# The last expert's output tiles finished one by one and written plainly, with an early load of the exponentials' table

**Profile.** One profiled execution on the slowest core, in us unless ns is written; L12 is line 12 of the kernel. 1 busy time (PEld: TensorE's weight loads), 2 busy tenths in 40 slices (PEclk: granted clock), 3 DMA queues, 4 the chain that ended last, 5 costly groups with the idle time before them and its releaser, 6 DMA issues.

```text
span 865.1 us, 14600 instructions
## 1 busy us (share of the span) xinstructions
PE 824.0 (95%) x5228; PEld 719.4 (83%) x5228; DVE 588.9 (68%) x1292; ACT 387.8 (45%) x717; POOL 322.2 (37%) x247
## 2 busy tenths in 40 slices
PE   8888999999999999999999999999999999999990
PEld 7474858868778688686788899999999999999990
DVE  7587788787788776888877666575656657574340
ACT  3647363373452632635344454454535445453330
POOL 7454103150031320302326306638183663814244
PEclk9999999999999999999999999999999999999996
DMA  8441411324004222031033523333444333321111
GB/s 266 128 122 28 123 37 42 84 50 121 14 25 121 51 65 69 25 99 37 1 122 97 170 71 98 85 99 61 110 98 101 83 87 101 60 62 20 19 19 19
DMA packets 93601, 66.86 MB, mean 77 GB/s; under 512 B 54726, under 2 KB 80508, under 8 KB 93544
## 3 DMA queue, kind: packets, MB, share of 16 engines
q1 hardware_dynamic: 39288, 54.27, 22.0%
q0 software_dynamic: 53088, 10.30, 8.7%
q10 hardware_dynamic: 1168, 1.57, 0.7%
HBM read 37.38 MB, written 14.27 MB: 60 GB/s over the span
## 4 chain that ended last, share of the span: by engine, by line
PE 80%; issue 4%; DVE 3%; ACT 2%; POOL 1%; DVEq 0%; ACTq 0%; POOLq 0%
PE bank L1633 20%; PE bank L1635 20%; PE bank L1634 20%; PE bank L1919 3%; PE bank L1920 2%; PE bank L1921 2%; PE bank L1773 2%; PE bank L1767 2%; DVE row_max L1303 2%; PE bank L1734 2%; ACT float_data L1123 1%; PE bank L1961 1%; PE bank L1866 1%; PE bank L1945 1%; PE bank L1640 1%
## 5 line engine op out<-in xcount | busy, mean ns | idle before, releaser
L1633 PE MATMUL bank<-split_operands 128*128 128x366 f32 (+4 forms) x1104 | 364.0, 330 | 1.6 <-POOL split_operands L940 0.9
L1635 PE MATMUL bank<-split_operands 128*128 128x366 f32 (+4 forms) x1104 | 359.5, 326 | 0.0
L1634 PE MATMUL bank<-split_operands 128*128 128x366 f32 (+4 forms) x1104 | 359.4, 326 | 0.0
L1633 PEld LDWEIGHTS bank<-split_operands 128*128 128x128 f32 (+1 forms) x1104 | 205.8, 186 | 17.2 <-issue 5.9
L1635 PEld LDWEIGHTS bank<-split_operands 128*128 128x128 f32 (+1 forms) x1104 | 205.5, 186 | 10.4
L1634 PEld LDWEIGHTS bank<-split_operands 128*128 128x128 f32 (+1 forms) x1104 | 205.9, 187 | 8.3
L1039 POOL DMA_INDIRECT out<-float_data,scatter_now x42 | 125.7, 2992 | 185.8 <-DVE float_data L1596 97.6
L1616 DVE TENSOR_TENSOR hidden<-bank,float_data 128x366 f32<-128x366 f32 x112 | 60.5, 540 | 114.0 <-PE bank L1635 114.0
L1222 ACT ACTIVATE float_data<-bank 128x366 f32<-128x366 f32 x112 | 53.5, 478 | 113.6 <-PE bank L1635 110.5
L1219 ACT CAST split_operands<-hidden 128x366 fp32r<-128x366 f32 x112 | 55.7, 497 | 68.3 <-DVE hidden L1616 68.3
L1014 POOL DMA_INDIRECT float_data<-z_scratch,gather_now x42 | 72.9, 1736 | 17.4 <-issue 16.2
(11 more groups left out here) (173 smaller groups left out, 1109.2 us busy)
## 6 DMA issues: line engine op xcount, KB each, us to landing
float_data<-in_L_ffn_W SPq DMA_DIRECT2D x21, 1024.0 KB, 8.7
split_operands<-split_operands SPq DMA_DIRECT2D x88, 128.0 KB, 2.3
float_data<-in_x SPq DMA_DIRECT2D x8, 512.0 KB, 4.4
z_scratch<-float_data SPq DMA_DIRECT2D x8, 512.0 KB, 3.1
out<-float_data SPq DMA_DIRECT2D x7, 512.0 KB, 2.8
split_operands<-split_operands SPq DMA_DIRECT2D x8, 192.0 KB, 3.8
float_data<-in_L_ffn_W1s SPq DMA_DIRECT2D x2, 512.0 KB, 8.8
float_data<-in_L_ffn_W3s SPq DMA_DIRECT2D x2, 512.0 KB, 7.4
```

Of the source, the lines that this page charges most:

```text
L1633: pe.matmul(o, lhs[0], rhs[0], start=first, stop=False)
L1634: pe.matmul(o, lhs[0], rhs[1], start=False, stop=False)
L1635: return pe.matmul(o, lhs[1], rhs[0], start=False, stop=last)
```

**Timings so far.**

| what | before |
|---|---|
| time, median of 3 runs | 865.51 us (865.47 to 865.97) |
| the profiled execution's own time | 866.94 us |
| its span | 865.1 us |
| busy: TensorE (PE) | 824.0 us, 95% |
| busy: VectorE (DVE) | 588.9 us, 68% |
| busy: ScalarE (ACT) | 387.8 us, 45% |
| busy: GpSimd (POOL) | 322.2 us, 37% |
| mean granted TensorE clock | 0.989 |

**Reference program.**

```python
x = x + tanh(g_xattn) * xattn(layernorm(x), ctx, ctx)        # 16 heads of 16, 77 keys, softmax
h = layernorm(x) * ln_g + ln_b
top_vals, top_idx = top_k(h @ Wr, 2);  gates = softmax(top_vals)
xe = rows of h by expert and slot                            # 7 experts x 732 slots
a, b = xe @ W1[e], xe @ W3[e]                                # FF = 1024
ye = (silu(a) * b) @ W2[e]
out = sum over a token's slots of gate * ye  +  shared expert of h
x = x + tanh(g_ffn) * out
```

**Change tried.** In the last expert's second half, the down products of the three row tiles are finished one after another: tile 0 along with the up steps, then tile 1, then tile 2; four more hidden tiles are kept for that in `late`. The rows of `out` that these three tiles will go to are gathered early in that expert, VectorE adds them to the scaled product, and the three indirect DMAs write without addition. In all experts GpSimd waits for each tile by itself rather than for three. Ahead of a block's first exponentials a one-column exponential is put on ScalarE (`exp_table`), after the last Silu. The eight PSUM banks become one tensor, so that one instruction covers two banks: a pair's two exponentials become one, and of a tile's three maxima two become one.

```diff
@@ -168,6 +168,7 @@
     do("residual", b)
     do("stack_maxima", b)
     up(2)
+    do("exp_table", b)
     do("logits", f)
     do("first_scores", b)
     do("logits_T", f)
@@ -209,6 +210,7 @@
     nxt("maxima_T")
     nxt("stack_maxima")
     up(7)
+    nxt("exp_table")
     down(6)
     do("last_hidden", f)
     nxt("first_scores")
@@ -566,6 +569,7 @@
     kbd = ar(101, KD, 8, SK)
     hTs = [ar(130, 2, KD, N), ar(106, 2, KD, N)]
     gT = ar(114, 2, RING, N)
+    late = ar(96, 2, NF - RING, HALF)
     ctx_s = ar(114, 2, KD, B * SK)
     k_s = ar(119, 2, KD, B * SK)
     xe = [ar(130, 2, KD, CAP), ar(96, 2, KD, CAP)]
@@ -617,8 +621,8 @@
     bq, bk, lng, lnb = (small[:, KD * j:KD * (j + 1)] for j in range(4))
     gx, gy = small[:, 8:9], small[:, 9:10]
     wrf = small[:, 10:].rearrange("p (k e) -> p k e", k=KD)
-    tgx = sb("tanh_gate_x", [P, 1])
-    tgf = sb("tanh_gate_f", [P, 1])
+    gates = sb("tanh_gates", [P, 3])
+    tgx, tgf, warm = (gates[:, j:j + 1] for j in range(3))
     passed = sb("all_set", [P, 1])
     nhalf = sb("minus_half", [P, TT])
 
@@ -634,7 +638,8 @@
     sidx = [sb("scatter_now0", [P, NR], I32), sb("scatter_now1", [P, NR], I32)]
     gw = [sb("gates_now0", [P, NR]), sb("gates_now1", [P, NR])]
 
-    bank = [ctx.enter_context(nc.psum_tensor(f"bank{j}", [P, 512], F32)) for j in range(8)]
+    banks = ctx.enter_context(nc.psum_tensor("bank", [P, 8, 512], F32))
+    bank = [banks[:, j] for j in range(8)]
 
     kscr = nc.dram_tensor("k_scratch", (2, D, B * SK), F32).ap()
     zscr = nc.dram_tensor("z_scratch", (T, D), F32).ap()
@@ -669,6 +674,12 @@
         g = Group(b)
         return ar(100 if b.at(NB - 1) else 68, TP, 3, NSL).rearrange("p (c t) k s -> p c t k s", t=g.nt)
 
+    def hidden_at(e, n):
+
+        if e.at(E - 1) and n % NF >= RING and n >= NF:
+            return late[:, :, n % NF - RING]
+        return gT[:, :, n % RING, 0:HALF]
+
     names = """passed consts_loaded small_loaded ctx_loaded wk_loaded wq_loaded stage_loaded0 stage_loaded1 shared_loaded0 shared_loaded1 shared_loaded2 x_loaded0 x_loaded1 ident_ready zeros_ready ones_ready pool_const
     tanh_done wkq_lo wsplit_hi wsplit_lo tbo_ready ctx_hi ctx_lo wr_hi wr_ready kps_ready k_hi k_lo k_stored vps_ready v_ready
     mv_ready rstd_pre rstd_ready xn_ready xb_ready xT_ready xh_ready xl_ready q_ready qh_ready ql_ready
@@ -678,7 +689,7 @@
     a_ready b_ready sil_done gmul_done gh_ready gl_ready acc_ready acc_done out_stored0 out_stored1
     dve_s1 dve_s2 choose_step slot_step table_step r_onehots r_counts counts_read r_totals rexp_done gates_ready r_const
     oh_row oh_column gate_parts oh_val placed place_added tok_next
-    gather_idx gathered0 gathered1 scattered ye_free
+    gather_idx gathered0 gathered1 scattered rows_gathered ye_free
     xeT_ready xe_hi xe_f xe_lo sidx_ready gw_ready""".split()
     sig = {n: sem(n) for n in names}
     stage_loaded = [sig["stage_loaded0"], sig["stage_loaded1"]]
@@ -1028,17 +1039,30 @@
         for c in range(2):
             pool.wait_ge(out_stored[c], 16 * NB // 2 + 16 * c)
 
+        def rows_of_last(e):
+
+            pool.wait_ge(sig["xeT_ready"], E * 2 * KD)
+            apart(pool)
+            for t in range(NR // 2, NR):
+                pool.indirect_dma_start(xg[1][0:RT, t, :], None, out2,
+                                        bass.IndirectOffsetOnAxis(ap=gidx[e.c][0:RT, t:t + 1].bitcast(U32), axis=0))\
+                    .then_inc(sig["rows_gathered"], 16)
+            pool.wait_ge(sig["rows_gathered"], 16 * (NR // 2))
+
         def expert(e):
+            if e.at(E - 1):
+                rows_of_last(e)
             for half in range(2):
                 if half == 1 and has_second_next(e):
                     pool.wait_ge(sig["xeT_ready"], (e.n + 1) * 2 * KD)
                     gather(e.next().next())
-                pool.wait_ge(sig["acc_done"], T // P + (e.n * 2 + half + 1) * (NR // 2))
-                apart(pool)
                 for t in range(half * NR // 2, (half + 1) * NR // 2):
+                    pool.wait_ge(sig["acc_done"], T // P + e.n * NR + t + 1)
+                    apart(pool)
+                    added = half == 1 and e.at(E - 1)
                     pool.indirect_dma_start(out2, bass.IndirectOffsetOnAxis(ap=sidx[e.c][0:RT, t:t + 1].bitcast(U32), axis=0),
                                             ye[0:RT, t, :], None, bounds_check=T - 1, oob_is_err=False,
-                                            compute_op=ALU.add).then_inc(sig["scattered"], 16)
+                                            **({} if added else {"compute_op": ALU.add})).then_inc(sig["scattered"], 16)
 
             pool.wait_ge(sig["scattered"], (e.n + 1) * NR * 16)
             pool.sem_inc(sig["ye_free"], 1)
@@ -1119,13 +1143,16 @@
             act.wait_ge(sig["scores_ready"], b.n * NPAIR + p + 1)
             if p >= 4:
                 act.wait_ge(sig["pv_done"], b.n * NPAIR + (p - 4) // 2 * 2 + 2)
-            for w in range(2):
-                last = act.activation(prob[p % 4][0:SK, w], bank[2 * (p % 2) + w][0:SK, :], ACT.Exp, scale=DH ** -0.5)
-            last.then_inc(sig["exp_done"], 1)
+            act.activation(prob[p % 4][0:SK], banks[0:SK, 2 * (p % 2):2 * (p % 2) + 2], ACT.Exp, scale=DH ** -0.5)\
+               .then_inc(sig["exp_done"], 1)
 
         def first_scores(b):
             for p in range(2):
                 exps(b, p)
+
+        def exp_table(b):
+
+            act.activation(warm[:, :], tgx[:, :], ACT.Exp)
 
         def scores(b, half):
             for p in range(2 + 2 * half, 4 + 4 * half):
@@ -1205,7 +1232,7 @@
                 xe_hi(Turn(0, 0), g)
 
         token_blocks(act, {"context": context, "weights": weights, "bias_keys": bias_keys, "stack_hi": stack_hi, "shared_hi": shared_hi,
-                           "hidden": hidden_hi, "first_scores": first_scores, "scores": scores, "attention_hi": attention_hi,
+                           "hidden": hidden_hi, "first_scores": first_scores, "scores": scores, "exp_table": exp_table, "attention_hi": attention_hi,
                            "transpose_x": transpose_x, "queries_out": queries_out, "maxima_T": maxima_T,
                            "transpose_z": transpose_z, "logits": logits, "up": up, "last_hidden": last_hidden,
                            "gate_exps": gate_exps,
@@ -1216,7 +1243,7 @@
             for n in range(2 * NF + 1):
                 if n >= 1:
                     act.wait_ge(sig["gmul_done"], base + n)
-                    act.copy(gT[:, 0, (n - 1) % RING, 0:HALF], gf[:, (n - 1) % 2, 0:HALF]).then_inc(sig["gh_ready"], 1)
+                    act.copy(hidden_at(e, n - 1)[:, 0], gf[:, (n - 1) % 2, 0:HALF]).then_inc(sig["gh_ready"], 1)
                 if n < 2 * NF:
                     act.wait_ge(sig["a_ready"], base + n + 1)
                     act.activation(sil[n % 2][:, 0:HALF], bank[2 * (n % 2)][:, 0:HALF], ACT.Silu)\
@@ -1299,9 +1326,13 @@
 
         def maxima(b, t):
             dve.wait_ge(sig["m_ready"], b.n * TT + t + 1)
-            for j, (h0, h1) in enumerate(MAX_HEADS):
-                last = dve.tensor_reduce(mx[:, t, h0:h1],
-                                         bank[max_banks(b, t)[j]][:, 0:(h1 - h0) * SK].rearrange("p (h t) -> p h t", t=SK), AX.X, ALU.max)
+            first, _, third = max_banks(b, t)
+            (_, n), (_, h0), (_, h1) = MAX_HEADS
+            n *= SK
+            dve.tensor_reduce(mx[:, t, 0:h0].rearrange("p (j h) -> p j h", j=2),
+                              banks[:, first:first + 2, 0:n].rearrange("p j (h t) -> p j h t", t=SK), AX.X, ALU.max)
+            last = dve.tensor_reduce(mx[:, t, h0:h1], bank[third][:, 0:(h1 - h0) * SK].rearrange("p (h t) -> p h t", t=SK),
+                                     AX.X, ALU.max)
             last.then_inc(sig["m_done"], 1)
             if b.at(0) and t == 0:
                 dve.wait_ge(sig["consts_loaded"], 32)
@@ -1590,11 +1621,18 @@
                 dve.wait_ge(sig["ye_free"], e.n + 1)
                 for c in range(2):
                     dve.wait_ge(out_stored[c], 16 * NB // 2 + 16 * c)
+            added = half == 1 and e.at(E - 1)
+            if added:
+                dve.wait_ge(sig["rows_gathered"], 16 * (NR // 2))
             for t in range(NR // 2):
-                dve.wait_ge(sig["acc_ready"], T // P + (e.n * 2 + half) * (NR // 2) + t + 1)
                 r = half * (NR // 2) + t
-                dve.tensor_scalar(ye[0:RT, r, :], bank[4 + t][0:RT, 0:D], gw[e.c][0:RT, r:r + 1], None, ALU.mult)\
-                   .then_inc(sig["acc_done"], 1)
+                dve.wait_ge(sig["acc_ready"], T // P + e.n * NR + r + 1)
+                if added:
+                    y = dve.scalar_tensor_tensor(out=ye[0:RT, r, :], in0=bank[4 + t][0:RT, 0:D], scalar=gw[e.c][0:RT, r:r + 1],
+                                                 in1=xg[1][0:RT, r, :], op0=ALU.mult, op1=ALU.add)
+                else:
```

(34 more changed lines are left out.)

**Outcome.** New time over old: 0.9887, so faster.

| what | before | after |
|---|---|---|
| time, median | 865.74 us (865.47 to 866.11, 4 runs) | 856.17 us (854.07 to 857.56, 4 runs) |
| ratio after to before | | 0.9887, 95% interval 0.9863 to 0.9911 |
| the profiled execution's own time | 866.94 us | 854.07 us |
| its span | 865.1 us | 852.3 us |
| busy PE | 824.0 us | 822.9 us |

The kernel became 9.6 us faster by the medians and 12.8 us by the spans of the two profiled executions. The profiled execution after is the shortest of its four, so its trace shows the change at its better end.

The account below looks back on a forecast made before the run. TensorE was taken as busy nearly to the end, leaving the tail behind the last matmul and the exponentials' starts to gain from: 865.5 - 8.8 - 2.5 - 1.0 = about 853 us, 849 to 858 in 8 of 10 cases.

Parts of the forecast that it names:

- The tail: Behind the last matmul, at the kernel's end: shorter issue and landing of the last scatters, 8.8 us saved in sum.
- The issue term: GpSimd after the last matmul: plain scatters issue like the gather, last issue ends about 4 us after it, 7.3 us sooner.
- The landing term: After the last scatter's issue: landing without read and addition may give 1.5 us more, an estimate.
- tiles 0 and 1 would be issued largely under tile 2's matmuls: Last expert's end: tile 2 takes 24 matmuls, 2.8 us, covering most issuing of tiles 0 and 1; one scatter stands behind.
- the early load: ScalarE before a block's first exponentials: the 1.28 us table load is hidden in an earlier wait, 2.5 us over the program.
- the merged instructions: Attention: one exponential per pair and one maximum fewer per tile save perhaps 1 us.
- every other period: Attention periods where TensorE still has a down step to run: about 1 us comes free in each from the early load.
- The periods with routing matmuls: Attention periods where routing matmuls hold the scores back: nothing comes free from the early load.
- The way to a slower end: Last expert: gathering after expert 5's scatters delays outputs and reordered down steps make TensorE wait; near 868 us, slower 0.02.

**Why the prediction came out right, and where its terms were off.**

The prediction was 853 us with a range of 849 to 858, and the change measured 856.17 us, inside it. **The main cause is the end of the kernel, where GpSimd's three indirect DMAs stood behind the last matmul: with only the tail part of the change the kernel took 855.96 us against 865.50, 9.5 us less.** The forecast was a gain of 12.5 us; the four runs show 9.6, and four later ones 12.9.

- *The tail, the time behind the last matmul, was predicted to lose 8.8 us and lost 9.97 in the traces (20.74 us before, 10.77 after).* The issue term had the right size: it ends 3.74 us after the last matmul, where about 4 was said, because a plain scatter takes 1.7 us to issue, as a gather does, and one that adds 2.9. The landing term was too small: 1.5 us was the estimate, and the time from the last issue to the end fell by 2.4 (9.45 to 7.03).
- *The prediction said that tiles 0 and 1 would be issued largely under tile 2's matmuls and one scatter would stand behind them.* As a picture this step failed. Of the three plain scatters only tile 0's starts before the last matmul ends (839.57; the others at 841.60 and 843.60, the matmul ends at 841.53), and in the kernel with only the tail part of the change the second starts just 0.23 us before. The tiles came when predicted: VectorE takes up tile 0 3.8 us and tile 1 2.8 us before the last matmul's end. What the step left out is the way from there to the issue, 0.48 us on VectorE and about 1.0 until GpSimd starts, which even a GpSimd that had been idle for 7.83 us let pass (839.57 to 840.58, with the new order and scatters that add).
- *That the issue still ended where predicted is partly luck.* Tile 2's own way, 0.48 and 1.0 and 1.67 us, would end about 3.2 us behind the last matmul, and the queue ahead of it adds 0.5 to that, an estimate from these rows. With scatters that add, the same order left the last scatter about 2.6 us late (it starts at 847.01, VectorE was through with its tile at 843.45). So the plain write is worth more than the order: with the new order and scatters that add the kernel took 861.37 us, with plain scatters in the old order 858.29.
- *The attention was predicted at 2.5 us for the early load and 1.0 for the merged instructions; two traces without a half-clock stretch put both together at 2.56 us (last matmul at 843.36 with the old attention, at 840.80 with the new).* The mechanism was right and the size per period was off. One microsecond was to come free in every other period (over eight periods that would be 4 us; why 2.5 stood in the sum was not said). The stage from the first scores to the last products got 0.63 us shorter in three of them, the merged exponentials included, because the first exponential, once the load was out of its way, waited 0.55 us for the scores. No run has the load without the merged instructions, so how the two share this is open. The periods with routing matmuls, where nothing was expected from the load, gained 0.24. In block 1 the 1.1 us gained turned into a wait for VectorE, 1.78 us instead of 0.57, and was lost.
- *The way to a slower end was that the late gathering of rows holds back the last expert's outputs and the new order makes TensorE wait.* The first half of it came about without harm. With rows gathered, the last expert's first scatter-add begins at 829.53, 12.0 us before the last matmul ends; with the new order and no gathering it began 19.7 us before (823.27 of 842.93). GpSimd's idle time took this up but for about 0.3 us at tile 0. The second half did not come about: the trace shows no wait of TensorE in the last expert, and its total busy time was 822.9 us against 824.0.
- *What the sum did not hold is the spread.* The four runs behind 856.17 lie between 854.07 and 857.56. Run again, the whole change took 853.04 us against 865.96 for the kernel before, three of four runs between 852.87 and 853.10; the median of all eight is 854.5. The profiled 854.07 shows one stretch of TensorE at half clock in block 1; there the transposes of x and of z lie 15.46 us apart and without the stretch 14.15, so it costs 1.3 us. Whether the longer runs have more such stretches is not shown: there is no trace of them, and their lower mean clock (0.990 and 0.991 against 0.993 and 0.994) also counts the half clock behind the last matmul, which alone brought a run without a stretch to 0.990.

**What to carry to other kernels.**

Where work queues behind the last matmul, price the queue by the engine that issues it: here a DMA that adds took 2.9 us to issue on GpSimd and a plain one 1.7, so a gather ahead of time and an addition on VectorE were worth more (7.2 us) than starting the queue earlier (4.1). A table load moved off the start of a stage is worth what the stage's next releaser leaves of it, here 0.63 of 1.28 us in three blocks, the merged exponentials included, and nothing in block 1, where VectorE ended last. With gains of 2 us, look at the granted clock by window in both traces before comparing them block by block; the mean over the span doesn't tell a stretch in the middle from an idle end.

**What was not expected of the hardware.**

- A scatter with addition of 122 rows of 1 KB not only issues slower than a plain one (2.92 us against 1.7) but leaves more behind: 9.4 us from the last issue to the end of the span against 6.7 to 7.0, whatever the order of the tiles.
- One stretch of TensorE at half clock (1.2 GHz), a few microseconds long, came in block 0 in two traces with the old attention, in block 0 or block 1 in two with the new one, and not at all in four others, with much the same idle times ahead: the idle times of block 1, 1.8 and 0.9 us, were passed at full clock in two traces. It cost 1.0 us in block 0 with the old attention (from the first scores to the last products with the values 11.56 us with it, 10.55 without) and 1.3 in block 1 with the new one (15.46 and 14.15 from the transposes of x to those of z).
- One exponential over two banks of PSUM (77 x 1024) took 1.02 us, and two over one bank each came at a pitch of 0.5 us, so merging saved almost nothing on ScalarE: four of the small ones took 2.05 us back to back and two of the large ones 1.93.
- Between the end of VectorE's work on a tile and the start of its scatter, 1.0 us passed although GpSimd was free: 839.57 to 840.58 with the new order and scatters that add (GpSimd idle for 7.83 us before), 840.07 to 841.11 with only the tail part of the change (idle for 0.58 us).
